# A masked attention over user histories on one core: the mask's term added on GpSimd, six lead tiles, gathers and both ends in another order

## What was changed

- `LEAD` goes from 4 to 6: the queries of tiles 4 and 5 too are made in the slot of their own mean. `early` on PE now holds for slots under 12 (10 before). ACT takes exponentials 0 and 1 at the end of slot 4.
- The sum of the mask's term and the decay's logarithm goes from DVE to POOL (`add_decay`, in slot 2, behind the products of tile 2); DVE waits for it (`hide_added`) where it added. `log_decay` stands in ACT's slot 2 behind the query's copy, ahead of the sums of tile 1; it stood in slot 1, behind the sums of tile 0.
- The eight context gathers go behind the products of slots 0 to 3, two in each; before, two stood ahead of the first products and one in each of slots 1 to 6. `gather(0)` goes from slot 6 to slot 4. `gather` reads a column of `first_row`; the copy and the semaphore between are gone.
- Tile 31: DVE does 21 rows and POOL 4; ACT has four sums of it in place of eight.
- The end on POOL: the block of tiles 28 and 29 is built at the head of slot 32, ahead of the inverse deviation of group 2 and the products of tile 31; before, in slot 33, behind them. The last block (tile 31) is built on DVE (`last_block`).
- The end on ACT: exponentials 28 and 29 stand at the head of slot 33, that of 30 ahead of `copy_weighted(28)`, that of 31 behind `copy_weighted(29)`.
- The end on PE: tiles 26 and 27 are folded ahead of the weighted sums of tile 28; the weights of group 3 are summed behind those of tile 31. `keep_busy` issues 6 matmuls ahead of tile 28's sums and none later; before, 8, and 3 each ahead of tiles 30 and 31.

```diff
 WX_BEHIND = 6
-LEAD = 4
+LEAD = 6
+LAST_TILE = NTILE - 1
 ROWS_AHEAD = 4
...
-DOTS = 17
+DOTS, DOTS_LAST = 17, 21
 GPROD = ROWS - DOTS
...
 POOL_OWN = 3
-BUSY_FIRST, BUSY_LEAD, BUSY_LAST = 13, 4, {NTILE - 4: 8, NTILE - 2: 3, NTILE - 1: 3}
+BUSY_FIRST, BUSY_LEAD, BUSY_LAST = 13, 4, {NTILE - 4: 6}
...
             return n if n < LEAD else n + 1
+
+        def dots_of(n):
+
+            return DOTS_LAST if n == LAST_TILE else DOTS
...
                     pool.wait_ge(gsums_done, (s - 1) * PAIR + t + 1)
-                nc.gpsimd.tensor_tensor(gprod[:, t, :].rearrange("p (r d) -> p r d", d=D), rows(at(s, t), DOTS, ROWS),
-                                        query[:, s % 2, t, :].unsqueeze(1).broadcast_to([P, GPROD, D]),
+                k = ROWS - dots_of(n)
+                nc.gpsimd.tensor_tensor(gprod[:, t, 0:k * D].rearrange("p (r d) -> p r d", d=D), rows(at(s, t), ROWS - k, ROWS),
+                                        query[:, s % 2, t, :].unsqueeze(1).broadcast_to([P, k, D]),
                                         ALU.mult).then_inc(gprod_ready, 1)
...
+            def add_decay():
+
+                pool.wait_ge(hidden_ready, 1)
+                pool.wait_ge(decay_ln, 1)
+                nc.gpsimd.tensor_tensor(hide_s[:, :], hide_s[:, :], decay_s[:, :], ALU.add).then_inc(hide_added, 1)
+
             def gather(g):
...
                     pool.wait_ge(short_part, g * LAST)
-                nc.gpsimd.tensor_copy(group_row[:, :], first_row[:, bass.ds(g, 1)]).then_inc(row_copied, 1)
-                pool.wait_ge(row_copied, g + 1)
-                pool.sem_inc(pool_passed, 1)
                 nc.gpsimd.indirect_dma_start(
                     out=taken[:, :, :].rearrange("p i d -> p (i d)"), out_offset=None, in_=items_rows,
-                    in_offset=bass.IndirectOffsetOnAxis(ap=group_row[:, :], axis=0)).then_inc(gathered, 16)
+                    in_offset=bass.IndirectOffsetOnAxis(ap=first_row[:, g:g + 1], axis=0)).then_inc(gathered, 16)
...
                 w = n - WX_BEHIND + 1
-                if tile(w) and w // PAIR == LAST_PAIR:
+                if n == NTILE:
+                    build_pblk(w + 1)
+                elif w == LAST_TILE - 1:
                     build_pblk(w, 1)
-                elif tile(w) and w % PAIR == 0:
+                elif tile(w) and w % PAIR == 0 and w // PAIR < LAST_PAIR - 1:
                     build_pblk(w)
...
                     products(n - 1)
-                if i == 6 and g < NGROUP:
+                if n < NGROUP:
+                    if n == 0:
+                        pool.wait_ge(rows_ready, 1)
+                    if n == 2:
+                        add_decay()
+                    gather_context(2 * n)
+                    gather_context(2 * n + 1)
+                if n == NGROUP:
+                    gather(0)
+                if i == 6 and 0 < g < NGROUP:
                     gather(g)
-                if 1 <= n < 2 * NGROUP - 1:
-                    gather_context(n + 1)
...
-            pool.wait_ge(rows_ready, 1)
-            gather_context(0)
-            gather_context(1)
             slots(slot)
...
                 keep_busy(wx_bank(s, t)[:, 3 * D:4 * D], BUSY_LAST.get(n, 0))
-                pe.wait_ge(pblk_ready, weighted_blocks(n))
+                if n == LAST_TILE:
+                    pe.wait_ge(last_block_ready, 1)
+                else:
+                    pe.wait_ge(pblk_ready, weighted_blocks(n))
                 sum_row_pairs(wx_bank(s, t), pblk, s, t, 1).then_inc(wx_done, 1)
...
                     nc.tensor.matmul(ps_group[:, 0:D], wq[:, :], wk[:, :], start=True, stop=True).then_inc(wqk_done, 1)
-                if i == 5 and g == NGROUP:
-                    sum_weights(g)
-                early = n < WX_BEHIND + LEAD
+                early = n < 2 * WX_BEHIND
+                if n == NTILE + 2:
+                    fold_pair(w // PAIR - 1)
                 if early and tile(n - 1) and query_slot(n - 1) == n:
...
                     weighted_sums(w)
+                if w == LAST_TILE:
+                    sum_weights(g)
                 if not early and tile(n - 1) and query_slot(n - 1) == n:
...
                     make_query(*divmod(n, PAIR))
-                if tile(w - 1) and w % PAIR == 0:
+                if n != NTILE + 2 and tile(w - 1) and w % PAIR == 0:
                     fold_pair(w // PAIR - 1)
...
                     src = gprod[:, t, r * D:(r + 1) * D]
-                    ins = nc.scalar.activation(src, src, ACT.Copy,
-                                               accum_out=score[:, s % 2, t, DOTS + r:DOTS + r + 1])
-                if b == GPROD:
+                    at_row = dots_of(n) + r
+                    ins = nc.scalar.activation(src, src, ACT.Copy, accum_out=score[:, s % 2, t, at_row:at_row + 1])
+                if b == ROWS - dots_of(n):
                     ins.then_inc(gsums_done, 1)
...
                 copy_query(n)
+                if n == 2:
+                    log_decay()
                 if tile(n - 1):
                     sum_products(n - 1, 0, GPROD)
-                if n == 1:
-                    log_decay()
+                if n == 2 * PAIR:
+                    exponential(0)
+                    exponential(1)
...
             def slot(n):
+                w = n - WX_BEHIND - 1
                 if n < LEAD:
...
                     return
-                if tile(n - WX_BEHIND - 1):
-                    copy_weighted(n - WX_BEHIND - 1)
+                if n == NTILE + 1:
+                    exponential(n - 5)
+                    exponential(n - 4)
+                if n == NTILE + 3:
+                    exponential(LAST_TILE - 1)
+                if tile(w):
+                    copy_weighted(w)
+                if n == NTILE + 4:
+                    exponential(LAST_TILE)
                 if n >= SLOTS_OF_GROUP and n % SLOTS_OF_GROUP == SLOTS_OF_GROUP - 1:
...
                     copy_mean(n - 1)
-                if n > LEAD + 1 and tile(n - 3):
+                if n > LEAD + 1 and tile(n - 3) and dots_of(n - 3) == DOTS:
                     sum_products(n - 3, ROWS_AHEAD, GPROD)
-                if n % PAIR == 1 and PAIR * 2 < n < NTILE + PAIR:
+                if n % PAIR == 1 and n <= NTILE:
                     exponential(n - 5)
                     exponential(n - 4)
-                if n in (NTILE + 3, NTILE + 4):
-                    exponential(n - 5)
                 if tile(n):
...
-                link(V.tensor_scalar(hide_s[:, :], hide_s[:, :], -1.0, BIG, ALU.add, ALU.mult))
+                V.tensor_scalar(hide_s[:, :], hide_s[:, :], -1.0, BIG, ALU.add, ALU.mult).then_inc(hidden_ready, 1)
...
-                dve.wait_ge(decay_ln, 1)
-                link(V.tensor_tensor(hide_s[:, :], hide_s[:, :], decay_s[:, :], ALU.add))
+                dve.wait_ge(hide_added, 1)
                 link(V.transpose(hide[:, :].rearrange("p (g r) -> p r g", r=ROWS),
...
+            def last_block():
+
+                dve.wait_ge(exp_done, NTILE)
+                dve.wait_ge(wx_done, NTILE - 2 * PAIR)
+                V.tensor_tensor(pblk[:, LAST_PAIR % 2, PAIR - 1, :, :], own_v.unsqueeze(1).broadcast_to([P, ROWS, TU]),
+                                ex[:, PAIR - 1, :].unsqueeze(2).broadcast_to([P, ROWS, TU]), ALU.mult
+                                ).then_inc(last_block_ready, 1)
+
             def lay_out_sums(s):
...
                                                  accum_out=score[:, k % 2, t, r:r + 1])
-                if a < b == DOTS:
+                if a < b == dots_of(s * PAIR + t):
                     ins.then_inc(dots_done, 1)
...
                 fin = has(g, 1, NGROUP)
-                for i in range(DOTS):
+                for i in range(dots_of(s * PAIR - 1)):
                     if i == 1 and k == 0 and has(g, 2, NGROUP):
...
                             if not has(s, 0) and fin and k == 0:
+                                last_block()
                                 for j in range(LAST):
```

12 lines of the change are left out of this document (6 added, 6 removed).

## The program it belongs to

```python
alpha = softplus(decay_alpha) + 1e-06
decay = exp(-alpha * age) * mask
mean_hist = (items * mask).sum(1) / (mask.sum(1) + 1e-06)
q = mean_hist @ Wq.T ;  k = items @ Wk.T ;  v = items @ Wv.T
scores = (q . k) / sqrt(128) + log(decay + 1e-12)       # masked items: -inf
long_term = softmax(scores) @ v
cnt = max(mask.sum(1), 1)
lastk = the 5 positions before cnt
short_term = mean of the items at lastk
g = sigmoid([mean popularity, mean age at lastk] @ gate_w.T + gate_b)
user = g * short_term + (1 - g) * long_term
out = layernorm(user) * gamma + beta
```

## The kernel as it stood

| | |
|---|---|
| median of 3 runs | 187.62 us (184.76, 187.62, 188.56) |
| the profiled execution | 185.52 us, its span 183.8 us |
| busy: PE, DVE, POOL, ACT | 158.4, 152.5, 144.1, 121.6 us |
| mean granted clock of TensorE | 0.956 |
| DMA in the 40 slices of the page from 9 to 147 us | 306 to 428 GB/s, but 233 in the slice near 62 us |

### Its profile

How to read it: one execution, slowest core, us unless ns; L and a number is a source line. 1 busy time by engine, 2 the same in 40 slices (tenths; PEclk the granted TensorE clock), 3 DMA queues, 4 the chain that set the end, 5 groups by cost and what they waited for, 6 DMA issues and landing times.

```text
span 183.8 us, 8155 instructions
## 1 busy us (share of the span) xinstructions
PE 158.4 (86%) x2811; PEld 126.6 (69%) x2811; DVE 152.5 (83%) x1281; ACT 121.6 (66%) x714; POOL 144.1 (78%) x110
## 2 busy tenths in 40 slices
PE   5864649879969999999899999997999999497990
PEld 5753546767747688878686888876878878275660
DVE  4569719958893999999999999999999999979303
ACT  2021664747847599888778889894889889577210
POOL 5608967698899598999899999989999995974301
PEclk9999966999995799999999999999999999999997
DMA  4899999999999589999999999999999810200000
GB/s 105 288 416 378 334 423 412 397 416 419 405 368 358 233 306 427 362 362 379 407 428 424 370 382 407 401 410 395 405 399 366 350 35 0 77 16 0 4 0 14
DMA packets 8008, 55.48 MB, mean 302 GB/s; under 512 B 2080, under 2 KB 3360, under 8 KB 4000
## 3 DMA queue, kind: packets, MB, share of 16 engines
q1 hardware_dynamic: 7152, 53.59, 74.4%
q0 software_dynamic: 576, 1.33, 2.1%
q10 hardware_dynamic: 240, 0.05, 0.1%
HBM read 54.70 MB, written 0.26 MB: 299 GB/s over the span
## 4 chain that ended last, share of the span: by engine, by line
POOL 44%; PE 19%; issue 16%; ACT 12%; DMA 4%; DVE 1%; SPq 1%; POOLq 0%; ACTq 0%; DVEq 0%
POOL gprod L343 27%; ACT gprod L570 9%; POOL mblk L321 7%; PE ps_acc L430 7%; PE ps_acc L438 5%; POOL pblk L332 5%; DMA x<-in_r_hist_items_dram 4%; POOL taken L383 2%; PE ps_group L449 1%; PE ps_query L463 1%; ACT query L605 1%; PE ps_acc L454 1%; POOL pop_taken L410 1%; POOL age_taken L410 1%; PE ps_group L477 1%
## 5 line engine op out<-in xcount | busy, mean ns | idle before, releaser
L879 DVE SCALAR_TENSOR_TENSOR junk_v<-x,ps_query 128x128 f32<-128x128 f32 x544 | 121.2, 279 | 12.6 <-ACT query L605 12.5
L570 ACT ACTIVATE gprod<-gprod 128x128 f32<-128x128 f32 x256 | 75.7, 301 | 20.8 <-POOL gprod L343 20.3
L343 POOL TENSOR_TENSOR gprod<-x,query 128x1024 f32<-128x1024 f32 x32 | 76.1, 2379 | 12.0 <-ACT query L605 10.7
L430 PE MATMUL ps_acc<-x,mblk 128*16 128x128 f32 x1600 | 57.8, 282 | 3.2 <-DMA x<-in_r_hist_items_dram 2.7
L438 PE MATMUL ps_acc<-x,pblk 128*32 128x256 f32 x768 | 51.3, 384 | 7.2 <-POOL pblk L332 6.4
L430 PEld LDWEIGHTS ps_acc<-x,mblk 128*16 128x16 f32 x1600 | 46.5, 99 | 7.1 <-issue 3.1
L570 ACT ACTIVATION_READ_ACCUMULATOR gprod<-gprod 128x1 f32 x256 | 49.3, 193 | 0.0
L879 DVE DVE_READ_ACCUMULATOR junk_v<-x,ps_query 128x1 f32 x544 | 44.6, 82 | 0.0
L438 PEld LDWEIGHTS ps_acc<-x,pblk 128*32 128x32 f32 x768 | 27.3, 110 | 19.5 <-issue 6.0
L332 POOL TENSOR_TENSOR pblk<-own,ex 128x800 f32<-128x800 f32 (+1 forms) x17 | 25.1, 1475 | 4.5 <-ACT ex L616 4.4
L321 POOL TENSOR_TENSOR mblk<-own,mask_f 128x800 f32<-128x800 f32 (+1 forms) x17 | 24.9, 1468 | 0.2
(11 more groups left out here) (112 smaller groups left out, 149.8 us busy)
## 6 DMA issues: line engine op xcount, KB each, us to landing
x<-in_r_hist_items_dram SPq DMA_DIRECT2D x31, 1600.0 KB, 9.0
x<-in_r_hist_items_dram SPq DMA_DIRECT2D x1, 832.0 KB, 7.9
x<-in_r_hist_items_dram SPq DMA_DIRECT2D x1, 768.0 KB
decay_s<-in_r_hist_age_hours_dram SPq DMA_DIRECT2D x4, 100.0 KB, 13.1
out_dram<-y SPq DMA_DIRECT2D x4, 64.0 KB, 4.3
...
```

Of the source, the lines that this page charges most:

```text
L343: nc.gpsimd.tensor_tensor(gprod[:, t, :].rearrange("p (r d) -> p r d", d=D), rows(at(s, t), DOTS, ROWS), query[:, s % 2, t, :].unsqueeze(1 ...
L430: ins = nc.tensor.matmul(dst[c:c + TU, 0:D], blk[:, s % 2, t, m, :], x[:, at(s, t), m * D:(m + 1) * D], start=(m < CG), stop=(m >= ROWS - CG))
L570: ins = nc.scalar.activation(src, src, ACT.Copy, accum_out=score[:, s % 2, t, DOTS + r:DOTS + r + 1])
L879: ins = V.scalar_tensor_tensor(out=junk_v[:, t, r, :], in0=x[:, at(s, t), r * D:(r + 1) * D], scalar=1.0, in1=c_query[t], op0=ALU.mult, op ...
```

## Forecast, written ahead of the run

VectorE was taken to bound the steady part, waits for queries the start, PE the end. 185.52 - 2.8 - 0.5 + 1.7 + 2.2 = 186.1, raised to 187.2 us; range of all 183.0 to 191.0, the forecast's own 184.5 to 189.5.

## Measured

The kernel now needs 0.73% less time.

The changed kernel takes 183.66 us (median of 21 runs, 182.20 to 187.59), the kernel before in the same comparison 185.61 (184.09 to 188.59). The ratio is 0.9927, with an interval of 0.9899 to 0.9955: 0.7% faster, some 1.35 us.

The account below looks back on a forecast made before the run.

Parts of the forecast that it names:

- What bounds the kernel: Whole kernel: VectorE sets the steady pace, waits for queries (12.0 us) at the start; PE is the bound at the end.
- Rival 1: Steady part: GpSimd, not VectorE, sets the pace; three times 0.8 us gained in place of 0.5, 185.3 us; chance 0.12.
- The add on GpSimd: Start, tile 2: GpSimd's add of the decay takes 1.9 us and ends at 29.9 us, against 30.36 on VectorE.
- Rival 3: Start: GpSimd's add takes twice VectorE's time, 4.4 us, and all behind it comes 2.5 us later, 189.7 us; chance 0.1.
- The start at full clock: Start: if PE's clock holds, dots of tile 7 begin at 54.2 instead of 57.96 us, 3.7 us sooner.
- Between 3.7 and 2.0 I take 2.8: Start: gain of 3.7 us at full clock, some 2.0 with one lower-clock stretch on PE; 2.8 taken.
- Rival 4: Start: both new PE waits bring 6.8 us at half clock, all on the path, 193.1 us; chance 0.13.
- The prediction's 0.9: Start: the 0.9 us allowed for PE's lower clock after its new waits before mean 3 and query 4.
- The gathers' 0.5: Steady part: gathers without the copy save GpSimd 0.8 us three times; 0.5 us counted, VectorE's idle time.
- 1.7 + 2.2 = 3.9: End: PE's last chain starts 1.7 us later by order; lower clock after its 5.0 us wait costs 2.2.
- Rival 2: End: its loss is hidden; 185.0 us if the clock holds, 183.3 if the 1.7 is hidden too; chance 0.2.
- + 1.1: Final sum: 186.1 raised to 187.2 us because the mean of four known times lay 1.1 above the profiled execution.

Follow-up runs that it names:

- e3: The changed kernel with the copy into group_row ahead of each of the four gathers put back; ratio to the kernel before 0.9951.
- e14: Kernel before with copy-free gathers behind products, decay's activations behind query 2, and GpSimd's products of tile 2 held until VectorE's add is done; ratio to the kernel before 0.9676.
- e1: The changed kernel with the end as it was before, keeping the changed start and gathers; ratio to the kernel before 0.9699.
- e4: The changed kernel with 16 more filler matmuls (32 passes) on PE ahead of the fold of tiles 26 and 27; ratio to the kernel before 0.9840.
- e6: The changed kernel with the add of the decay back on VectorE, ahead of the transpose; ratio to the kernel before 0.9875.
- e9: The changed kernel with the old end and the add of the decay back on VectorE; ratio to the kernel before 0.9626, median 178.8 us.
- e5: The changed kernel with GpSimd's add of the decay ahead of its products of tile 2 instead of behind them; ratio to the kernel before 0.9932.
- e8: The changed kernel with only the first four queries behind their own mean, as before (LEAD 4); ratio to the kernel before 0.9897.
- e11: The kernel before with copy-free gathers and GpSimd's gathers behind the products; the decay's activations stay ahead of query 2; ratio to the kernel before 0.9719.
- e10: The kernel before with copy-free gathers and the decay's activations behind query 2; GpSimd's gathers stay in their old order; ratio to the kernel before 0.9736.

## Afterwards

### Why the prediction was wrong, point by point

**What bounds the kernel: right.** DVE in the steady part, queries at the start, PE at the end. Rival 1, GpSimd as the bound of the steady part, falls with e3's short waits and the full windows of DVE; at the start, however, it is GpSimd's queue that sets when DVE gets its queries.

**The add on GpSimd: the size right, the comparison wrong.** I took 1.9 us; it took 1.88. Rival 3's 4.4 us fall. But I worked them out from DVE's 2.21 us as if these were the add's own, and they held a stretch in which DVE stood beside GpSimd's products: by itself it takes 0.99 us (e14). The Trainium skill, GPSIMD Engine Reference, section 4.1, has GpSimd take about twice as long for a two-input elementwise operation; 1.88 over 0.99 agrees. The Trainium skill, GPSIMD Engine Reference, section 8, says that the two engines share their way to SBUF and that an instruction of VectorE with two inputs there has to contend for it; 2.86 against 0.99 us agrees with that as well. I had read the one rule against a row in which the other was at work.

**The start at full clock: right.** Put on the clock of the kernel before (1.10 us back), the trace has the end of the add at 29.7 us (worked out: 29.9), dots 4 at 38.6 (38.8), dots 6 at 49.2 (49.7), dots 7 at 53.7 (54.2). The gain is 4.24 us, where the working gave 3.7 (0.8 of it is gather 0's copy, which the working had in its list for GpSimd without saying so).

**"Between 3.7 and 2.0 I take 2.8": the step that failed.** I took 0.9 us off for a fall of the clock. The fall came, as the windows show at 37 us, and a row among them:

```profile
37.50:38.00 0.50, 0.50 (x6) 0.28 (x9) 0.50 (x7) 0.50 (x5) 0.48 (x2) 0.50 1.02 411
...
37.86 3.08 PE L445 MATMUL ps_acc<-x,mblk 128*16 128x128 f32 x50
```

The masked sums of tile 5 took 3.08 us in place of 1.70. But DVE had the queries of tiles 4 and 5 by 43.0 us and began dots 5 at 43.71 without a wait, and GpSimd came to the products of tile 5 only later:

```profile
42.69 0.28 ACT L625 ACTIVATE query<-ps_query 128x128 f32<-128x128 f32 x1 [0.58 <-PE ps_query L478]
...
44.51 2.39 POOL L349 TENSOR_TENSOR gprod<-x,query 128x1024 f32<-128x1024 f32 x1
```

So the 1.4 us are lost on an engine that was ahead of both. From dots 1 on the other runs show no price for it either: the lower clock held for 3.41 us there in the changed kernel and in e1, for 6.83 in e4, and dots 1 to 7 took 34.50, 34.41 and 34.33 us; with the add on DVE, 3.41 us of it in e6 and none in e9 gave 33.88 and 33.94. In e3 (10.24 us) and e5 (6.82) DVE did wait for exponentials behind slow masked sums, 1.1 and 1.3 us, but e5's start is no longer for it, and e3's is longer by what the copy took in GpSimd's queue. Ahead of dots 1, where nothing is in stock, the lower clock did cost: in the changed kernel, e4 and e8 it held for 6.8 us from 10 us on, and dots 1 begin at 20.1 to 20.3 us, in all other runs at 18.5 to 19.2. The prediction's 0.9 was not for that stretch, and since e1, e5 and e6 run the same code up to there without it, it is not the change's doing. Rival 4, which needed over 4 of 6.8 us on the path, falls; what spoke against it in my own text, DVE's stock of two tiles' queries, should have set the middle value too.

I was also wrong about where the gain comes from, though this did not enter the sum. I let the early queries of tiles 4 and 5 remove the wait before dots 4; e8 shows that this only moves the break (to dots 5), e11 and e10 that the order of the gathers and the decay's place bring most of the start's gain (4.1 and 2.9 us alone, 4.4 together).

**The gathers' 0.5: right within what can be told** by e3's 0.45 us and the steady part's 0.35; against the 104.3 us of most profiles without the copy it is 0.9. One effect I had not counted: the last gather's copy stood ahead of the products of tile 31. In the kernel before these began 0.04 us after dots 31 (163.19 and 163.15 us); in e1, which has the same end without the copy, 1.09 us before them (156.53 and 157.62), and e1's end is 19.48 us against 20.65. That the missing copy is the cause of these 1.2 us is argued from the order on GpSimd; no run undid that one copy alone.

**The end: right in mechanism and size.** The block of tiles 28 and 29 ahead, the inverse deviation in 0.57 us, the products of tile 31 in 1.25 us, the fold waiting for copy 27, PE empty (4.14 us, worked out 5.0), then the lower clock. I priced it at 1.7 + 2.2 = 3.9; against the same gathers under the old end it is 4.26, in the parts 1.87 and 2.39. Rival 2, the hidden end, falls. Measured from the kernel before only 3.09 of it shows: without the copy the old end is 1.2 us shorter by itself.

**"+ 1.1": the second step that failed.** I raised the sum from 186.1 to 187.2, because the profiled execution lay below the median of the few runs shown. Against more runs the kernel before has 185.61 us, and its profiled execution (185.52) was a typical one.

Put together: 186.1 with -4.24 for -2.8, -0.35 for -0.5 and +3.09 for +3.9 is 184.0 us, 0.4 above the median. Of the 3.5 us between forecast and result, 1.1 is the raise, 1.4 the start, 0.7 the end and the gathers together, and 0.3 is left over.
